# An earlier copy of the value sums, and key parts stored once in device memory

## The diff under test

In layer 0 ScalarE's copy of the value sums moves from step 12 to step 11. The key parts are stored once instead of three times, and the load reads the same 24 rows three times through a repeated dimension; what lands in SBUF is the same. The query parts are stored as before.

```diff
-ACT_TAKE, ACT_COPY, ACT_HI = ((6, 6), (12, 10), 15)
+ACT_TAKE, ACT_COPY, ACT_HI = ((6, 6), (11, 10), 15)
...
-    k_stack = nc.dram_tensor("k_stack", (LAYERS, B, PARTS, PARTS, D * H, L), BF16, kind="Internal").ap()
+    k_stack = nc.dram_tensor("k_stack", (LAYERS, B, PARTS, D * H, L), BF16, kind="Internal").ap()
...
-        unit_stored = [Signal(sem(f"stored_{u}"), k, 16) for u, k in zip(UNITS, (3, 6, 6, 3))]
+        unit_stored = [Signal(sem(f"stored_{u}"), k, 16) for u, k in zip(UNITS, (1, 2, 6, 1))]
...
-                    for r in range(PARTS):
-                        if name in ("k0", "k1"):
-                            dst = k_stack[int(name[1]), b, r, :, 0:P, :]
-                            sp.dma_start(dst.rearrange("i c k -> c i k"), src).then_inc(done, 16)
-                        elif name == "krem":
-                            for layer in range(LAYERS):
-                                dst = k_stack[layer, b, r, :, P:C, :]
-                                sp.dma_start(dst.rearrange("i c k -> c i k"),
-                                             src[layer * CT:(layer + 1) * CT]).then_inc(done, 16)
-                        else:
+                    if name in ("k0", "k1"):
+                        dst = k_stack[int(name[1]), b, :, 0:P, :]
+                        sp.dma_start(dst.rearrange("i c k -> c i k"), src).then_inc(done, 16)
+                    elif name == "krem":
+                        for layer in range(LAYERS):
+                            dst = k_stack[layer, b, :, P:C, :]
+                            sp.dma_start(dst.rearrange("i c k -> c i k"),
+                                         src[layer * CT:(layer + 1) * CT]).then_inc(done, 16)
+                    else:
+                        for r in range(PARTS):
                             dst = q_stack[0, b, :, r, 0:P, :]
...
-                sp.dma_start(ks[0:STACK, g, :, :], k_stack[layer, b].rearrange(
-                    "j i (d h) k -> (j i d) h k", d=D)[:, HG * g:HG * g + HG, :]).then_inc(kq_in[g].sem, 16)
+                sp.dma_start(ks[0:STACK, g, :, :], k_stack[layer, b:b + 1].rearrange(
+                    "a i (d h) k -> a (i d) h k", d=D)[:, :, HG * g:HG * g + HG, :].broadcast_to(
+                    (PARTS, PARTS * D, HG, L))).then_inc(kq_in[g].sem, 16)
```

## The computation

```python
q = hidden_states @ Wq
k_text = text @ Wk;  v_text = text @ Wv
logits = einsum('bhqd,bhkd->bhqk', q_h, k_h) * scale
text_out = softmax(logits) @ v_h
...
text_probs = softmax((q @ k_text.T) * scale)
sem = ((text_probs @ text) @ ip.T) * scale
fused = scores + 0.5 * sem[:, None]
ip_out = (softmax(fused) * spatial_mask) @ ip_v_h
out = (text_out + ip_out) @ Wout + bout + residual      # layer 0
...
out = (out_text + out_ip) @ Wo.T + bo + residual        # layer 1, no sem
```

## Where the time went without the edit

| | us |
|---|---|
| median of 3 runs | 839.09 (838.68 to 839.71) |
| profiled execution, its own time | 840.47 |
| its span | 838.7 |
| busy: PE, DVE, ACT, POOL | 762.2, 615.6, 533.4, 358.4 |
| HBM read, written | 59.80 MB, 49.96 MB |
| 122 to 142 us: PE busy, granted clock, DMA share | 20.00, 1.00, 0.99 |
| 142 to 162 us: the same | 17.20, 0.83, 0.97 |
| 242 to 522 us: PE busy, granted clock, DMA share | 244.05, 1.00, 0.36 |

### Its profile

How to read it: one execution, slowest core, us unless ns; L and a number is a source line. 1 busy time by engine, 2 the same in 40 slices (tenths; PEclk the granted TensorE clock), 3 DMA queues, 4 the chain that set the end, 5 groups by cost and what they waited for, 6 DMA issues and landing times.

```text
span 838.7 us, 18625 instructions
## 1 busy us (share of the span) xinstructions
PE 762.2 (91%) x5872; PEld 421.7 (50%) x5872; DVE 615.6 (73%) x1569; ACT 533.4 (64%) x1139; POOL 358.4 (43%) x829
## 2 busy tenths in 40 slices
PE   6999999878888888888888888899999999999996
PEld 4666766524454444444454444445545545455453
DVE  6444444388978888888879888777787887878871
ACT  2444443337767777676777777767667667667674
POOL 1222222236657665676657566633232332323321
PEclk9999999869999999999999999999999999999998
DMA  8999999953333325243433431233332232332311
GB/s 244 333 315 300 299 313 336 315 198 99 90 108 100 123 80 158 65 117 93 137 99 104 138 96 52 64 107 94 99 89 79 80 88 72 87 84 76 87 29 28
DMA packets 94348, 114.80 MB, mean 137 GB/s; under 512 B 8349, under 2 KB 73885, under 8 KB 94237
## 3 DMA queue, kind: packets, MB, share of 16 engines
q1 hardware_dynamic: 94260, 113.72, 45.0%
HBM read 59.80 MB, written 49.96 MB: 131 GB/s over the span
## 4 chain that ended last, share of the span: by engine, by line
PE 55%; issue 21%; POOL 8%; ACT 8%; DVE 7%; SPq 1%; DMA 1%; POOLq 0%; ACTq 0%; DVEq 0%
PE pv_bank L746 16%; PE by_key L728 14%; PE by_query L699 10%; ACT probs L933 6%; PE by_key L733 4%; PE pv_bank L756 3%; POOL probs L474 3%; DVE probs L1102 3%; PE misc L792 2%; POOL probs L530 2%; DVE fused L1073 1%; ACT sums L951 1%; PE misc L783 1%; PE misc L811 1%; PE misc L812 1%
## 5 line engine op out<-in xcount | busy, mean ns | idle before, releaser
L933 ACT ACTIVATE probs<-by_key 128x512 f32<-128x512 f32 x400 | 219.4, 590 | 62.4 <-PE by_key L728 49.1
L728 PE MATMUL by_key<-qs,ks 120*128 120x256 bf16 x1280 | 229.3, 276 | 7.2 <-DVE mx L1073 1.7
L699 PE MATMUL by_query<-ks,qs 96*128 96x512 bf16 x640 | 207.8, 386 | 4.2 <-DVE mx L1073 4.2
L933 ACT ACTIVATE probs<-probs 128x512 f32<-128x512 f32 x240 | 144.6, 622 | 70.8 <-DVE probs L1102 62.6
L746 PE MATMUL pv_bank<-probs,vtile 128*32 128x256 f32 x2560 | 171.1, 385 | 0.8 <-ACT probs L933 0.8
L1076 DVE TENSOR_REDUCE mx<-by_query 128x2 f32<-128x870 f32 x160 | 168.9, 1056 | 0.0
L728 PEld LDWEIGHTS by_key<-qs,ks 120*128 120x128 bf16 x1280 | 99.8, 98 | 136.6 <-issue 66.4
L517 POOL TENSOR_TENSOR weighed<-weighed,mask_sb 128x64 f32<-128x64 f32 x80 | 23.4, 292 | 266.7 <-DVE weighed L1086 266.7
L1065 DVE TENSOR_REDUCE mx<-by_query 128x2 f32<-128x154 f32 x320 | 100.9, 315 | 38.7 <-PE by_query L699 34.5
L746 PEld LDWEIGHTS pv_bank<-probs,vtile 128*32 128x32 f32 x2560 | 67.1, 109 | 85.8 <-issue 32.5
L1073 DVE CUSTOM_DVE_ANT_0 fused<-by_query,ctx_sb 128x435 bf16<-128x435 f32 x160 | 92.0, 604 | 0.0
(11 more groups left out here) (117 smaller groups left out, 955.7 us busy)
## 6 DMA issues: line engine op xcount, KB each, us to landing
ks<-k_stack SPq DMA_DIRECT2D x80, 288.0 KB
k_stack<-probs SPq DMA_DIRECT2D x48, 384.0 KB, 4.3
qs<-q_stack SPq DMA_DIRECT2D x80, 144.0 KB
sem_k_dram<-probs SPq DMA_DIRECT2D x16, 512.0 KB, 4.6
sem_k<-sem_k_dram SPq DMA_DIRECT2D x12, 512.0 KB, 5.2
k_stack<-probs SPq DMA_DIRECT2D x48, 96.0 KB, 3.1
q_stack<-probs SPq DMA_DIRECT2D x24, 192.0 KB, 2.2
q_stack<-q_parts SPq DMA_DIRECT2D x24, 192.0 KB, 3.2
```

The source lines that it names most:

```text
L699: mm = pe.matmul(by_query_bank[j % 2][:, t, :], qs[0:MROW, g, j, t * P:(t + 1) * P], ks[0:MROW, g, j, :], start=True, stop=True)
L728: mm = pe.matmul(o[:, c * S:(c + 1) * S], ks[0:KROWS, g, j, k * P:(k + 1) * P], qs[0:KROWS, g, j, :], start=(not here or c == 0), stop=not ...
L933: act.activation(place, src, ACT.Exp, scale=SCALE).then_inc(probs_ready.sem, 1)
```

## Measured

Change in run time: -2.7%.

The changed kernel takes 817.32 us (median of 4 runs, 812.99 to 818.43) against 839.19 us for the kernel before: a ratio of 0.973, 95% interval 0.9694 to 0.9766. The profiled execution took 817.7 us, its span is 815.9 us. The change adds one line to the source, so L757 after is L756 before, and so on.

What follows compares the result with a forecast made beforehand. The prediction took layer 0's chain of waits to run through the copy of the value sums, with VectorE next once TensorE is freed. It summed 839 - 21 (copy) - 4 (preparation) = 814 us, range 801 to 828.

Steps and rivals of the forecast that it cites:

- The copy frees TensorE, and VectorE comes next: Layer 0: TensorE's 1.1 us wait per group goes, VectorE then limits the gain; 21 us saved over eight items.
- The preparation ends sooner: End of the preparation: the stall behind key stores goes with a third of the key bytes; 4 us saved.
- The load costs nothing: Layer 1 keeps its time: loads move the same bytes into SBUF, groups ahead of use; 0 us in the sum.
- The other side that was named: Repeating load on fewer DMA engines delays rows of maxima: 0.6 us over 80 groups, 48 us, 862 us; chance of slower 0.03.

## Looking back

### Why the prediction was right in its sum, and wrong in one step

The forecast was 814 us, from 801 to 828 us, and faster; measured were 817.3 us. It was the sum of a copy term, a preparation term and no cost for the load. The main cause of the measured outcome is the copy of the value sums: with the kernel before changed in that one entry the time was 815.6 us against 839.2 us, and layer 0, from VectorE's first add to its last, took 339.7 us instead of 363.9 us. With the key parts stored once and loaded by the repeating load, but the copy left where it was, it was 842.9 us, half a per cent slower than before.

- **The copy frees TensorE, and VectorE comes next.** Right in its waits. TensorE's 32.7 us of waiting for the copy in a window of 280 us went. The forecast said that VectorE's wait before the maxima would vanish and most of its wait before the adds would stay: with the copy alone the first went from 13.6 us to no line, the second from 19.0 to 25.1 us, and VectorE's wait of 8.2 us in the group that projects the next queries went too. That VectorE alone sets the pace now is not shown: in about the stretch from first to last add TensorE was idle for 46.5 of 364 us before and for 15.1 of 340 us with the copy alone, VectorE for 56.7 and 35.6 us. TensorE is the busiest engine, and its busy time for the same products rose from 317.5 to 324.9 us, which took back part of what the waits gave. The size was a little short: 21 us were forecast, 2.6 us an item, and 24.2 us measured, 3.0 us an item.
- **The preparation ends sooner.** Right in kind, mis-sized: 4 us were forecast, for TensorE's stall behind the key stores. TensorE's last product of the preparation started 6.8 us sooner, at 159.2 instead of 166.0 us, and the first add of layer 0 came 7.6 us sooner. Of the 6.8 us about 3.0 us are the stall, and 3.1 us the clock, which the term left out: before, TensorE stood idle for 2.8 us there and was then granted 0.50, the lower of its two levels, over 151.5 to 157.5 us, so that the products behind the stall took 7.3 us instead of 4.1 us; after the change it had no stall there and stayed at 1.00. The other 0.7 us were there ahead of the stall. The clock's part is chance in some measure: with the copy alone, whose preparation is that of the kernel before, TensorE stood idle for 2.2 us, stayed at 1.00 and started its last product at 161.4 us. The term also left out the start of layer 0, where the first rows of maxima go out behind the last key stores: with the copy alone TensorE then waited 4.8 us for them and the first add came only 1.6 us sooner than before, with the change it waited 0.9 us.
- **The load costs nothing.** This step failed: "Layer 1 keeps its time: loads move the same bytes into SBUF, groups ahead of use." The bytes are the same and no engine's wait is put down to the load itself, but it runs on few DMA engines and what is queued behind it is late. Read from the change against the same kernel with three plain loads, it costs 5.0 us in layer 0 and 4.2 us in layer 1, and the time falls from 817.3 to 808.1 us without it. The transfer of the residual (the layer's input, added to its output) took 6.5 us to land, before the change 3.8 us and with plain loads 3.2 us. In layer 0 GpSimd waited 5.2 us for it and made its semantic adds late: ScalarE waited 12.6 us for these adds, with plain loads 7.0 us, and TensorE 8.9 us instead of 3.9 us for ScalarE's copies of the scores. The chain of waits runs through the residual's transfer in six of the eight items of layer 0, with plain loads in none. In layer 1 GpSimd waited 23.1 us for the residual, but the chain does not pass there; it runs four times through the transfer of the rows of maxima, which TensorE needs for its scores by key, and with plain loads once.
- **The other side that was named** had the mechanism, a repeating load on fewer DMA engines with the rows of maxima behind it, at 48 us, as if each of 80 groups paid 0.6 us. No run shows this 0.6 us. The load cost about 9 us in all: of the 80 groups only few wait, for the residual 15 (GpSimd), which the rival did not name, and for the rows of maxima 18 (TensorE's weight loads; 8 with plain loads). It should have been a term of the sum, not a rival.

So the total held in part by luck: two terms that were too small, by 3.2 and 3.6 us, stood against a cost of about 9 us that was left out.

The Trainium skill's page DMA: Bandwidth & Descriptors, section Rules for kernel authors, states that an outermost dimension smaller than 16, such as a leading broadcast of c copies, confines the whole transfer to at most c engines. This case agrees: the repeating load, whose outermost dimension is 3, ends on a DMA share of 0.18 to 0.19, which is three of 16 engines. That these are three engines working all the time, and not more of them in part, is read from the share and was not seen engine by engine.

### What to carry to other kernels

When an engine waits for a copy, look at what the copying engine does in program order just ahead of it: here a copy of 0.38 us stood behind an exponential that waited for another engine's add, and one step earlier it shortened layer 0 by 24.2 us. Then ask which engine comes next, and count its waits on the one that is freed: here not all of them went, and the gain was less than the freed engine's wait. And price a DMA by its shape as well as its bytes: a load with a small repeated dimension outermost lets rows be stored once but can hold up the transfers behind it, and a few plain loads of the same rows do better, here 808.1 against 817.3 us.

### What was not expected of the hardware

- A load that no engine was seen to wait for delayed others: with the repeating load ahead of it the residual landed after 6.5 us instead of 3.8 us, and the store of the output after 6.6 us instead of 3.9 us.
- The same load did most harm where stores filled the DMA engines (a DMA share of 0.98 over 142 to 162 us with the copy alone): with the key parts still stored three times, the repeating load made the time before layer 0's first add 15.3 us longer (196.6 against 181.3 us), ScalarE waited 16.1 us instead of 5.2 us for key stores, and a granted clock of 0.50 over 160 to 166 us has a part in it.
- TensorE's granted clock at the end of the preparation differs between executions of the same work: in 150 to 160 us it was 0.66 in the kernel before and 1.00 with the copy alone, after 8.68 and 7.77 us of busy time in the 10 us ahead. These preparations have the same instructions, and reached the first add at 182.9 and 181.3 us.
